# LN1 by groups, first scores in other PSUM banks, and reordered loads and clears at the start of an attention and mixture-of-experts kernel

### Which function is being tuned?

```python
x = x + xattn(layernorm(x), ctx, ctx, mask, Wq, bq, Wk, bk, Wv, bv, Wo, bo)   # softmax(q k^T / sqrt(8) - 1e30 (1 - mask)) v, then Wo + bo
x = x + ffn(layernorm(x), gate_w, c_fc, fc_bias, c_proj, proj_bias)
# ffn: logits = x @ gate_w; top 2 of 8 experts, softmax over the two; at most 1280 tokens per expert, in order of rank
#      h = gelu(x_e @ c_fc[e] + fc_bias[e]);  y = h @ c_proj[e] + proj_bias[e];  out = sum of weight * y
```

### Which lines change?

LN1's statistics are taken group by group, with `bn_aggr` in place of seven small operations; groups 0 to 2 before the loop, 3 to 7 inside its first two passes. Half of unit 1's first scores goes to the two `heads` banks and is computed before the loop, the other half in its first quarter. The large GpSimd memsets are gone: `sum_to`, half of `v_both` and `fill` are cleared by DMA from `zeros`, the other half of `v_both` by ScalarE. Tables are made before the first statistics. The remaining 20 tiles of x are loaded after the mask columns and those clears. Each clear of `lines` and `parts` now waits for one more half-turn (`shifted`). Some projections go to other banks, so that fewer wait for each other.

```diff
-        LN1_PARTS = ((0, TG), (TG, 3 * TG), (3 * TG, TILES))
+        LN1_STEPS, LN2_STEPS, ROUTE_STEPS, PLACE_STEPS, WINDOW_STEPS, SLOT_STEPS = TG + 1, 8, 11, 7, 6, 8
@@ sync
             load_ctx(0)
+            load_x(0, TG, x_loaded[0])
             sp.dma_start(wk_s, wk).then_inc(s["wk_loaded"], 16)
+            sp.dma_start(wq_s, wq).then_inc(s["wq_loaded"], 16)
             load_ctx(1)
-            sp.dma_start(res[:, TG:TILES, :], x_v[:, TG:TILES, :]).then_inc(s["x_loaded"], 16)
+            load_x(TG, 2 * TG, x_loaded[1])
+            sp.dma_start(wo_s, wo).then_inc(s["wo_loaded"], 16)
+            sp.dma_start(wv_s, wv).then_inc(s["wv_loaded"], 16)
+            load_x(2 * TG, 3 * TG, x_loaded[2])
+            sp.wait_ge(s["zeros_made"], 1)
+            sp.dma_start(sum_to[:, :, :, :].rearrange("p b h c -> p (b h c)"), zeros[:, 0:BG * 64]).then_inc(s["sums_cleared"], 16)
             sp.wait_ge(s["cT_done"], 1)
             load_ctx(2)
...
                         sp.dma_start(mask_cols[r:r + UNIT, :, a, :], by_unit[part]).then_inc(s["maskT_placed"], 16)
+            for w in range(2):
+                sp.dma_start(v_both[:, 1, 8 * D * w:8 * D * (w + 1)], zeros[:, :]).then_inc(s["values1_cleared"], 16)
             sp.wait_ge(s["cT_done"], 2)
             load_ctx(3)
+            filled_row = fill[:, :, :].rearrange("p j r -> p (j r)")
+            sp.dma_start(filled_row[:, 0:8 * D], zeros[:, :]).then_inc(s["fill_cleared"], 16)
+            sp.dma_start(filled_row[:, 8 * D:J * ROW], zeros[:, 0:J * ROW - 8 * D]).then_inc(s["fill_cleared"], 16)
+            load_x(3 * TG, TILES, s["x_rest_loaded"])
+            sp.wait_ge(s["fill_made"], 1)
+            for e in range(E):
+                sp.wait_ge(s["shifted"], e + 1)
+                sp.dma_start(lines_fill[:, e, :], filled_row).then_inc(s["filled"], 16)
+                if e % 4 == 3:
+                    sp.wait_ge(s["cT_done"], 3 + e // 4)
+                    load_ctx(4 + e // 4)
...
             for c in range(2 * N // (8 * P)):
+                sp.wait_ge(s["shifted"], E + c + 1)
                 sp.dma_start(parts_zero[c], zeros[:, :]).then_inc(s["zeroed"], 16)
@@ gpsimd
             rstd1_of(0)
-            for i in range(2):
-                pool.memset(v_both[:, i, :], 0.0).then_inc(s["values_cleared"], 1)
-            pool.memset(sum_to[:, :, :, :], 0.0).then_inc(s["sums_made"], 1)
+            rstd1_of(1)
+            rstd1_of(2)
...
-            pool.memset(fill[:, :, :], 0.0).then_inc(s["fill_made"], 1)
@@ scalar
+            for w in range(2):
+                copy(v_both[:, 0, 8 * D * w:8 * D * (w + 1)], zeros[:, :], s["values0_cleared"])
             copy_cT(0)
-            copy_xT(0)
             act.wait_ge(s["setup"], 1)
             copy_k(0)
+            copy_cT(1)
+            copy_xT(0)
             copy_q(0)
@@ vector
+            def statistics1(g):
+                for t in range(g * TG, (g + 1) * TG):
+                    v.bn_stats(stats[:, t, :], res[:, t, :]).then_inc(s["stats_done"], 1)
+                dve.wait_ge(s["stats_done"], (g + 1) * TG)
+                for t in range(g * TG, (g + 1) * TG):
+                    v.bn_aggr(aggr1[:, t, :], stats[:, t, :]).then_inc(ln1_step, 1)
+                dve.wait_ge(ln1_step, g * LN1_STEPS + TG)
+                v.tensor_scalar(minus_mean1[:, g * TG:(g + 1) * TG], aggr1[:, g * TG:(g + 1) * TG, 0], -1.0, None, ALU.mult).then_inc(ln1_step, 1)
...
             tops(0, FRONT, 1)
             tops(0, BACK, 2)
             split_tops(0)
             tops(1, FRONT, 3)
-            tops(1, BACK, 4)
-            split_tops(1)
-            statistics1(2)
             normalise1(2)
             for g in range(GROUPS - 2):
-                tops(2 * g + 2, FRONT, LEAD + 4 * g + 1)
+                if g == 0:
+                    tops(2, FRONT, LEAD)
+                    tops(1, BACK, LEAD + 1)
+                    split_tops(1)
+                    dve.wait_ge(s["x_rest_loaded"], 16)
+                    statistics1(3)
+                else:
+                    tops(2 * g + 2, FRONT, LEAD + 4 * g + 1)
...
                 split_tops(2 * g + 2)
+                if g <= 1:
+                    statistics1(4 + 2 * g)
...
                 tops(2 * g + 3, FRONT, LEAD + 4 * g + 3)
+                if g <= 1:
+                    statistics1(5 + 2 * g)
@@ tensor, prologue
             task_cT(0)
-            task_xT(0)
             pe.wait_ge(s["wk_loaded"], 16)
-            pe.wait_ge(s["xT_copied"], 1)
             task_k(0)
+            task_cT(1)
...
+            task_xT(0)
+            task_k(1)
+            task_q(0)
+            pe.wait_ge(s["out_bias_done"], 1)
             pe.wait_ge(s["mask_placed"], 16 * 4)
             turn(0, FRONT + BACK, None, ())
+            task_v(0)
+            turn(1, FRONT, None, ())
             task_xT(1)
...
             task_tops(0)
-            turn(1, FRONT + BACK, None, ())
             pe.wait_ge(s["maskT_placed"], 16 * 24)
...
                 turn(2 * g + 2, FRONT, 2 * g, BACK)
+                if g == 0:
+                    pe.wait_ge(s["top_done"], 3)
+                    turn(1, BACK, None, ())
```

More of the change, by code:

```diff
@@ L109, in xattn_moe @@
         score = stack.enter_context(nc.psum_tensor("score", [P, 4, 512], F32))
-        bank = [score[:, i, :] for i in range(4)] + [stack.enter_context(nc.psum_tensor(f"bank{i}", [P, 512], F32))[:, :] for i in range(4, 8)]
+        heads = stack.enter_context(nc.psum_tensor("heads", [P, 2, 512], F32))[:, :, :]
+        misc = [stack.enter_context(nc.psum_tensor(f"misc{i}", [P, 512], F32))[:, :] for i in range(2)]
+        bank = [score[:, i, :] for i in range(4)] + [heads[:, i, :] for i in range(2)] + misc
         o_bank, r_bank, misc_a, misc_b = bank[4:8]
@@ L156, in xattn_moe @@
         stats = sb("stats", [P, TILES, 6])
-        ln = sb("ln", [P, 5, TILES])
-        minus_mean1, rstd1, shift1 = ln[:, 0, :], ln[:, 3, :], ln[:, 4, :]
+        aggr1 = sb("aggr1", [P, TILES, 2])
+        ln = sb("ln", [P, 4, TILES])
+        minus_mean1, half1, rstd1, shift1 = (ln[:, i, :] for i in range(4))
         ctx_s = [sb(f"ctx_s{i}", [P, TG, D]) for i in range(2)]
@@ L227, in xattn_moe @@
         s = {n: sem(n) for n in names}
-        x_loaded0, ln1_step = s["x_loaded0"], s["ln1_step"]
+        ln1_step = s["ln1_step"]
+        x_loaded = [sem(f"x_loaded{g}") for g in range(3)]
         ctx_loaded = [s["ctx_loaded0"], s["ctx_loaded1"]]
@@ L278, in load_ctx, with load_x @@
                 sp.dma_start(ctx_s[g % 2][:, :, :], ctx_v[:, g * TG:(g + 1) * TG, :]).then_inc(ctx_loaded[g % 2], 16)
+            def load_x(t0, t1, done):
+                sp.dma_start(res[:, t0:t1, :], x_v[:, t0:t1, :]).then_inc(done, 16)
             load_ctx(0)
[L281 removed]
+            load_x(0, TG, x_loaded[0])
             sp.dma_start(wk_s, wk).then_inc(s["wk_loaded"], 16)
[L283 removed]
+            sp.dma_start(wq_s, wq).then_inc(s["wq_loaded"], 16)
             load_ctx(1)
[L285 to L287 removed]
+            load_x(TG, 2 * TG, x_loaded[1])
[4 more added lines that the diff above has]
+            sp.dma_start(sum_to[:, :, :, :].rearrange("p b h c -> p (b h c)"), zeros[:, 0:BG * 64]).then_inc(s["sums_cleared"], 16)
             sp.wait_ge(s["cT_done"], 1)
@@ L301, in _ @@
                         sp.dma_start(mask_cols[r:r + UNIT, :, a, :], by_unit[part]).then_inc(s["maskT_placed"], 16)
+            for w in range(2):
+                sp.dma_start(v_both[:, 1, 8 * D * w:8 * D * (w + 1)], zeros[:, :]).then_inc(s["values1_cleared"], 16)
             sp.wait_ge(s["cT_done"], 2)
             load_ctx(3)
+            filled_row = fill[:, :, :].rearrange("p j r -> p (j r)")
[9 more added lines that the diff above has]
+                    load_ctx(4 + e // 4)
             sp.dma_start(fc_b[:, :], fc_bias).then_inc(s["ffn_loaded"], 16)
             sp.dma_start(pj_b[:, :, :], proj_bias.rearrange("e a d -> a e d").to_broadcast([P, E, D])).then_inc(s["ffn_loaded"], 16)
[L307 to L310, removed]
             for c in range(2 * N // (8 * P)):
-                if c % 2 == 0 and c < 2 * (GROUPS - 4):
-                    sp.wait_ge(s["cT_done"], 3 + c // 2)
-                    load_ctx(4 + c // 2)
+                sp.wait_ge(s["shifted"], E + c + 1)
                 sp.dma_start(parts_zero[c], zeros[:, :]).then_inc(s["zeroed"], 16)
+                if c in (3, 7):
+                    sp.wait_ge(s["cT_done"], 5 + c // 4)
+                    load_ctx(6 + c // 4)
             def load_weights(e, par):
@@ L375, in _, with rstd, rstd1_of @@
             pool.wait_ge(s["consts_made"], 5)
-            def rstd(variance, half, out_, n, gate, done):
-                pool.tensor_tensor(half, variance, eps_t[:, 0:n], ALU.add).then_inc(s["rstd1_half"], 1)
-                pool.wait_ge(s["rstd1_half"], gate)
+            def rstd(variance, half, out_, n, turn, halfway, done):
+                pool.tensor_tensor(half, variance, eps_t[:, 0:n], ALU.add).then_inc(halfway, 1)
```

(82 more changed lines are left out.)

79 lines of the change are left out of this document (34 added, 45 removed).

### What did one profiled run look like?

How to read it: one execution, slowest core, us unless ns; L and a number is a source line. 1 busy time by engine, 2 the same in 40 slices (tenths; PEclk the granted TensorE clock), 3 DMA queues, 4 the chain that set the end, 5 groups by cost and what they waited for, 6 DMA issues and landing times.

```text
span 387.3 us, 13323 instructions
## 1 busy us (share of the span) xinstructions
PE 292.0 (75%) x5524; PEld 249.9 (65%) x5524; DVE 210.2 (54%) x684; ACT 166.1 (43%) x287; POOL 181.0 (47%) x229
## 2 busy tenths in 40 slices
PE   1565786999899899898972008999999999999100
PEld 0135665787778788787852005989989989999100
DVE  5947731546575675674624505466556666553145
ACT  1243271686767495645432102562452652533000
POOL 3420801020555537466476740077675766767600
PEclk9986586999999899998985555999999999999855
DMA  7431295303044101011110114243342533201199
GB/s 207 138 64 44 111 396 190 133 11 136 28 170 137 38 12 52 15 49 32 33 52 28 55 55 130 61 148 89 112 111 89 170 100 92 80 34 51 42 351 299
DMA packets 37552, 40.14 MB, mean 104 GB/s; under 512 B 6362, under 2 KB 30300, under 8 KB 37484
## 3 DMA queue, kind: packets, MB, share of 16 engines
q1 hardware_dynamic: 32088, 30.73, 25.0%
q0 software_dynamic: 4608, 8.50, 6.3%
q10 hardware_dynamic: 800, 0.09, 0.2%
HBM read 19.13 MB, written 21.22 MB: 104 GB/s over the span
## 4 chain that ended last, share of the span: by engine, by line
PE 69%; issue 10%; DVE 7%; DMA 5%; POOL 4%; ACT 2%; SPq 1%; POOLq 0%; ACTq 0%; DVEq 0%
PE bank L1361 14%; PE score L1341 13%; PE score L1114 6%; PE bank L1157 5%; PE score L1109 4%; PE bank L1163 4%; PE bank L1025 3%; PE score L1099 3%; POOL lines L428 3%; PE bank L1174 2%; PE bank L1042 2%; PE bank L1329 2%; PE bank L1038 2%; DMA hT<-parts 2%; PE bank L1049 2%
## 5 line engine op out<-in xcount | busy, mean ns | idle before, releaser
L464 POOL DMA_INDIRECT parts<-probs,y_at x80 | 79.5, 993 | 58.5 <-DVE probs L967 37.8
L633 ACT ACTIVATE hT<-score,fc_e 128x512 f32<-128x512 f32 (+1 forms) x96 | 56.0, 618 | 80.2 <-PE score L1341 78.8
L428 POOL DMA_INDIRECT lines<-row,rows_at x64 | 62.9, 983 | 28.7 <-issue 20.7
L717 DVE TENSOR_REDUCE top<-score 128x16 f32<-128x1024 f32 x32 | 38.9, 1220 | 44.3 <-PE score L1109 44.3
L1361 PE MATMUL bank<-pj_s,hT 128*128 128x128 f32 x512 | 60.0, 276 | 0.0
L1361 PEld LDWEIGHTS bank<-pj_s,hT 128*128 128x128 f32 x512 | 58.4, 192 | 0.0
L1114 PE MATMUL score<-q_half,k_half 32*128 32x128 f32 x512 | 47.1, 310 | 1.3 <-issue 1.3
L1114 PEld LDWEIGHTS score<-q_half,k_half 32*128 32x128 f32 x512 | 43.2, 203 | 2.3 <-issue 1.7
L524 ACT ACTIVATE probs<-score 128x1024 f32<-128x1024 f32 x32 | 32.5, 1022 | 22.0 <-PE score L1119 21.5
L1109 PE MATMUL score<-k_half,q_half 32*128 32x128 f32 x512 | 37.2, 297 | 0.3 <-issue 0.3
L1109 PEld LDWEIGHTS score<-k_half,q_half 32*128 32x128 f32 x512 | 36.5, 209 | 1.2 <-issue 0.5
(11 more groups left out here) (187 smaller groups left out, 559.5 us busy)
## 6 DMA issues: line engine op xcount, KB each, us to landing
lines<-xs SPq DMA_DIRECT2D x8, 655.0 KB, 7.0
xs<-lines SPq DMA_DIRECT2D x7, 655.0 KB
parts<-zeros SPq DMA_DIRECT2D x8, 512.0 KB, 4.8
ctx_s<-in_ctx SPq DMA_DIRECT2D x8, 256.0 KB, 3.7
fc_s<-in_L_ffn_c_fc SPq DMA_DIRECT2D x8, 256.0 KB
pj_s<-in_L_ffn_c_proj SPq DMA_DIRECT2D x8, 256.0 KB
v_both<-parts SPq DMA_DIRECT2D x3, 512.0 KB, 5.6
hT<-parts SPq DMA_DIRECT2D x3, 512.0 KB, 6.4
```

Of the source, the lines that this page charges most:

```text
L428: pool.indirect_dma_start(lines, bass.IndirectOffsetOnAxis(ap=rows_at[g % ROWS][:, t, k:k + 1], axis=0), row[g % ROWS][:, t, :], None, bou ...
L464: pool.indirect_dma_start(parts, bass.IndirectOffsetOnAxis(ap=y_at[par][:, j:j + 1], axis=0), y_s[par][:, j, :], None, bounds_check=2 * N ...
L633: act.activation(hT[:, c, a:b], bank[c][:, 0:b - a], ACT.Gelu, bias=fc_e[par][:, c:c + 1]).then_inc(s["gelu_done"], 1)
L717: v.reduce_max(top[u % 2][:, rows[0]:rows[0] + 2, :], score[:, rows[0]:rows[0] + 2, :].rearrange("p i (c k) -> p i c k", k=S), AX.X).then_ ...
```

### What were the times without the change?

| what | value |
|---|---|
| time, median of 3 | 386.82 us (386.79 to 387.88) |
| profiled execution: its time, its span | 389.09 us, 387.3 us |
| busy: PE, PEld, DVE, ACT, POOL | 292.0, 249.9, 210.2, 166.1, 181.0 us |
| mean granted TensorE clock | 0.874 of full speed |
| PE busy in 0 to 21.5, 21.5 to 33.56, 33.56 to 62, 62 to 90 us | 6.51, 8.29, 18.60, 27.32 us |
| granted clock in these four stretches | 1.00, 0.86, 0.68, 0.90 |
| peak DMA rate of any fortieth of the span | 396 GB/s |

### What was predicted before the run?

Up to 62.5 us no engine was taken to bound the kernel, TensorE waiting on other engines, then busy nearly throughout; 9.5 + 4.4 + 5.2 less 3 to 4 for x gave about 15.5 us saved: 371.3 us, range 364 to 379.

### Faster or slower?

New time over old: 0.9725, so faster.

The changed kernel takes 378.44 us (375.76 to 383.42, four runs) against 387.35 us (386.79 to 388.73, four runs) for the kernel before beside it: a ratio of 0.9725, 95% interval 0.9669 to 0.978, so 2.2 to 3.3% less time. The ratio is of fast executions alone, and one of the changed kernel's four, 383.42 us, was in a slower state. The forecast was 371.3 us, 364 to 379: the time lies in the range, near its slow end, and of the 15.5 us some 9 came by the medians, 10.5 by the two profiled executions. The profiled execution took 378.62 us, its span is 376.8 us.

A forecast was written before the change was run, and what follows sets the result against it.

The forecast's parts named there:

- an earlier door: Start of the loop: without GpSimd's memset of v_both the mask is split earlier, loop begins near 24 instead of 33.56, 9.5 us.
- the wait behind the block of statistics: First pass of the loop: the statistics of 20 tiles and TensorE's wait of 4.43 us behind them leave.
- a stall of TensorE: Before the second pass: most of the 5.22 us TensorE waits for nothing shown, in the burst of DMA clears, comes back.
- a later x: First pass: 1.3 MB of x behind about 1.9 MB of transfers lands near 32 to 34 us; VectorE waits, costing 3 to 4.
- no engine bounds the kernel before pass 2: Up to 62.5 us, where the second pass begins, TensorE waits in a chain of other engines' work.
- passed the gain on: After 62.5 us TensorE is busy nearly throughout, so what the start saves should reach the end nearly whole.

### Why was the prediction right in direction and too hopeful in size?

In what follows the loop's door is the start of the loop's first turn, a pass has four quarters, and pass 2 is the second pass. The forecast was a sum: 9.5 us for an earlier door, 4.4 for the wait behind the block of statistics, 5.2 for a stall of TensorE, less 3 to 4 for a later x, 15.5 in all.

- **Main cause.** It is that the statistics of the last 20 tiles no longer stand in one block of VectorE's work. Taken group by group in the old kernel, they gave 380.29 us against 387.42, some 7 (by the interval of the ratio 5.5 to 9.9) of the roughly 9 us of the whole change. That kernel also starts its burst of DMA clears 5.9 us later, but the burst's gaps only moved with it (2.15 and 2.82 us instead of one of 5.22). The prediction counted 4.4 us for this, TensorE's wait behind the block, and the term was undersized. In the trace of the old kernel with grouping, the first three quarters of the loop shrank from 18.5 to 10.6 us, 2.3 us by less idle time and 5.6 us because TensorE was granted the full clock there and not 0.54 of it. (That is one trace, but all four executions had a mean granted clock of 0.899 to 0.909, against 0.882 to 0.899 before.) The prediction has no term for the clock. How much of the 7 us is the wait and how much the clock, no run separates; the changed kernel ran these quarters at 0.57, in 16.0 us. The reverse was tried too: with the block back in the changed kernel, and its x loaded ahead of the mask, the time was 384.35 us beside 378.42 for a kernel with grouping on the same chip. But there TensorE waited 6.26 us for the mask and entered the loop 5.1 us later, so that run speaks for the order of the loads more than for the block.

- **Where the changed kernel's own trace has the gain.** Its lead is 5.1 us at the door, 7.8 at the second quarter, 7.7 at the fourth, 12.9 at pass 2, 11.3 at the last turn and 10.5 at the end. The door less the cost of x was forecast as some 6 us, and 5.1 came. The first quarter gave 2.7 us and not 4.4: the half of unit 1's scores that was moved behind the door, for which the forecast counted nothing, stands there from 30.34 to 32.69 us. The second and third quarters gave nothing. The prediction said that no engine bounds the kernel before pass 2, but in these quarters TensorE at the lower clock is the limit in both kernels: busy 9.79 of 10.2 us before and 9.88 of 10.3 after, at 0.57 and 0.56. The fourth quarter gave the 5.2 us of the stall.

- **The stall in issue: the step that failed.** The prediction took "most of" the 5.22 us gap of TensorE as regained, because the clears by DMA would be spread, and had the gain reach the end nearly whole. They were spread, and that gap left; but TensorE's waits for nothing shown between 45 and 182 us only fell from 13.0 to 11.8 us. Gaps of 1.15, 2.30 and 1.47 us stand in later passes, and the lead fell from 14.4 us at the third pass to 11.3 at the last turn. With all clears put back into one burst, a gap of 3.19 us returned and the kernel still took 378.45 us. With the clears of one DRAM buffer left out, the sum of gaps fell to 9.0 us, though the time (376.96 us) stayed within the spread of the runs. The bytes were moved, not removed, and most of the stall moved with them. Taking this term out of the forecast sum leaves 10.3 us, about what was measured, but that is luck: the other terms did not come as forecast either.

- **The loop's door: wrong, and without weight.** Forecast was a loop that begins near 24 us, since GpSimd's memset would no longer stretch a cast to 3.59 us; it began at 28.45. The cast did shrink to 0.19 us, but the store of the mask, behind the loads of x and context, took 4.79 us to land (2.2 before, and 2.7 with 512 KB of those loads moved behind the mask). The load of the mask's rows took another 3.62 us while the DMA engines were hardly used (a busy share of 0.12 to 0.24 from 13.5 to 18.5 us); why so long stays open. With the 512 KB moved, the loop began at 24.75, and the kernel took 378.42 us all the same, because VectorE then waited 4.33 us for the rest of x and TensorE 3.05 us for VectorE. Nor was the memset itself the key any more: put back into the changed kernel it stretched only the normalise behind the mask, and the loop began at 27.28. On the row of the memset: the Trainium skill, "SBUF — State Buffer", section "Who interferes with whom", says that GpSimd and VectorE share one pair of ports, held by one instruction at a time; by that rule, the stretched cast and normalise agree (3.59 and 4.28 us beside a memset of 3.54).

- **The late x: nearly right, and its cost absent by luck.** Forecast was that x lands near 32 to 34 us, that VectorE waits for it, at a cost of 3 to 4 us, and that the third quarter begins near 36. It landed near 34.9, and the statistics that need it ran at 34.98 without a wait, because the door was 4.4 us later than forecast; the third quarter began at 38.82. Four kernels with the new prologue and the grouping (the changed kernel itself, with its clears in one burst, with the memset put back, and with the mask's transfers ahead) entered the loop between 24.75 and 28.45 us and began their last turn within 0.4 us of each other, 165.74 to 166.12: in these traces x, the gaps and the clock take again what one start gains.

- **The rest.** The 11.3 us of lead at the last turn reached the end as 10.5, so the routing and expert stages passed the gain on, as forecast.

### What carries over to other kernels?

Before a stall is booked as gain, ask whether its cause is removed or only moved: transfers that are spread over a loop still make every later part wait a little. When a start is shortened, follow the new order of the loads to the next thing that is late; here an earlier mask only met a later x. And read the granted clock of every stretch before a price is put on it: where the engine that sets the pace is at half its clock, earlier inputs gain nothing, and a wait removed may gain more than its own length.

### What did the runs show of the hardware?

- TensorE's clock made up the larger part of some differences. In the kernel with the grouping undone it had waited 6.26 us for the mask, then was granted 0.50, its 1.2 GHz level, from 20 to 50.5 us, although it was busy 10.65 of the 11.5 us from 33.5 to 45; the old kernel with grouped statistics had 1.00, its 2.4 GHz level, from 35.3 to 51.5 us. The changed kernel shows both prices of the same 16 matmuls of a scoring: 1.27 us at 22.27, in a stretch at 0.87, and 1.92 us at 30.77, in one at 0.50.
- TensorE's gaps without a releaser depend on other traffic of the DMA engines. The profile's own DMA table shows 43 packets and 0.70 MB of instructions in a span. In the record of DMA packets, every such gap of half a microsecond or more between 45 and 182 us, in all eight traces, ends 1.2 to 1.6 us after one of these packets has landed. The packets take 0.9 to 1.5 us each; what differs is when they start. Behind the gap of 5.22 us the packet started at 59.44, 2.8 us after TensorE had run dry, behind that of 2.30 us at 87.21, as it ran dry, and behind gaps of about 1 us more than 1 us before. With 512 KB of clears and 256 KB of context issued at 84 us, TensorE stood still from 87.21 to 89.51; without the clears the gap at that place was 0.34 us. The Trainium skill, "Runtime: NRT & Kernel Launch", section "Instruction fetch mechanics", says that the sequencer streams its instructions in 16 KiB blocks by a DMA queue of its own and that crossing a block is mostly hidden; by that rule the size agrees (0.70 MB in 43 packets), but "mostly hidden" does not hold here, where such waits add up to 13.0 us between 45 and 182 us in the old kernel and 11.8 in the new one.
